# Session scores on a graph: two buffers for a one-hot of sorted chunks and its place in ScalarE's order, and a new split of the score tiles

### What does this kernel compute?

```python
N, D, B, L, NNZ = 12500, 128, 512, 50, 200000       # LAYERS = 2, W_K = 12.0
def spmm(h):                                         # adj_row is sorted
    return segment_sum(adj_val[:, None] * h[adj_col], adj_row, num_segments=N)
h = acc = E
for _ in range(2):
    h = l2norm(spmm(h)); acc = acc + h
items_emb = acc / 3
seq  = take_along_axis(items_emb[items], alias_inputs[..., None], axis=1)    # [B, L, D]
mask = (inputs != 0)[..., None]
hs   = sum(seq * mask, axis=1) / sum(mask, axis=1)
nh   = tanh(concat([pos, seq], -1) @ w1)
nh   = sigmoid(nh @ glu1_w.T + glu1_b + (hs @ glu2_w.T)[:, None, :])
sess = sum((nh @ w2 * mask) * seq, axis=1)
scores = (12 * l2norm(sess)) @ l2norm(items_emb).T                           # [B, N]
```

### Which lines change?

The one-hot buffer is doubled and used by the parity of the unit, and ScalarE makes the one-hot of unit u+1 ahead of its copy of the rows of unit u, within a period; from a period's last unit to the next period's first, both of even number, the order stays copy first. The constant AHEAD goes from 5 to 14: slots 9 to 12 take 3, 4, 3 and 4 tiles of the batch where they took 1, 1, 1 and 2, and 6 tiles instead of 15 are left for the 15 stages of the next batch.

```diff
-        oh = take(CU * P)
+        oh = take(2 * CU * P).rearrange("p (k c) -> p k c", k=2)
...
-        AHEAD = 5
+        AHEAD = 14
...
 # TensorE, block_rows(layer, i, u)
-  last = mm(brow_ps[at, c * D:(c + 1) * D], oh[:, c * P + j * TILE:c * P + (j + 1) * TILE],
+  last = mm(brow_ps[at, c * D:(c + 1) * D], oh[:, u % 2, c * P + j * TILE:c * P + (j + 1) * TILE],
             gnat_b[:, min(b % CH * LANES + j, BLK - 1), :], start=True, stop=True,
...
 # ScalarE, one_hots(layer, i, u)
-  nc.scalar.activation(oh[:, 0:n], dist[:, 0:n], ACT.Relu, bias=plus_one[:, 0:1], scale=-1.0
+  nc.scalar.activation(oh[:, u % 2, 0:n], dist[:, 0:n], ACT.Relu, bias=plus_one[:, 0:1], scale=-1.0
...
 # ScalarE, unit(layer, i, u, final)
                 if u + 1 < UNITS:
                     distances(layer, i, u + 1)
+                    one_hots(layer, i, u + 1)
                     copy_rows(layer, i, u)
-                    one_hots(layer, i, u + 1)
                 elif not final:
                     distances(layer, i + 1, 0)
                     copy_rows(layer, i, u)
                     one_hots(layer, i + 1, 0)
```

### What does the profiler show before the change?

One profiled execution on the slowest core, in us unless ns is written; L12 is line 12 of the kernel. 1 busy time (PEld: TensorE's weight loads), 2 busy tenths in 40 slices (PEclk: granted clock), 3 DMA queues, 4 the chain that ended last, 5 costly groups with the idle time before them and its releaser, 6 DMA issues.

```text
span 2945.7 us, 98841 instructions
## 1 busy us (share of the span) xinstructions
PE 2586.4 (88%) x36445; PEld 2126.0 (72%) x36446; DVE 2135.6 (72%) x7070; ACT 1667.7 (57%) x3638; POOL 2119.7 (72%) x2040
## 2 busy tenths in 40 slices
PE   3889999999999999997699999999999999847888
PEld 3677777777777777776478888887887888714444
DVE  6688888888888888885257777777776776525555
ACT  1355555555555555555067666676676766634554
POOL 6777777777777777773777777777777777557750
PEclk8799999999999999999599999999999999957999
DMA  6522111222112112121522222222222222211434
GB/s 139 68 51 54 50 50 50 54 51 54 50 49 53 50 51 52 50 51 38 147 55 75 62 62 69 62 69 69 61 69 62 69 69 62 56 48 52 138 123 175
DMA packets 185714, 200.28 MB, mean 68 GB/s; under 512 B 103512, under 2 KB 142386, under 8 KB 185234
## 3 DMA queue, kind: packets, MB, share of 16 engines
q0 software_dynamic: 65024, 133.10, 17.9%
q1 hardware_dynamic: 120210, 60.75, 7.5%
HBM read 155.19 MB, written 38.51 MB: 66 GB/s over the span
## 4 chain that ended last, share of the span: by engine, by line
PE 51%; POOL 14%; DVE 14%; issue 11%; ACT 8%; DMA 1%; DVEq 1%; SPq 0%; ACTq 0%; POOLq 0%
PE py L733 15%; POOL arena L632 14%; PE win L712 8%; PE win L745 7%; PE py L745 6%; DVE stages L1384 4%; PE pt L772 3%; ACT arena L1043 3%; PE pm L722 3%; DVE arena L1362 2%; DVE temps L1426 2%; PE py L933 2%; PE pt L924 2%; ACT stages L1037 1%; PE win L942 1%
## 5 line engine op out<-in xcount | busy, mean ns | idle before, releaser
L632 POOL DMA_INDIRECT arena<-in_L_rec_E,idx_ring x916 | 1045.7, 1142 | 311.3 <-issue 262.2
L632 POOL DMA_INDIRECT arena<-h_scratch,idx_ring x916 | 881.1, 962 | 319.3 <-issue 314.7
L1384 DVE TENSOR_SCALAR stages<-arena,stages 128x128 f32<-128x128 f32 x2700 | 767.7, 363 | 431.3 <-PE py L745 207.5
L733 PE MATMUL py<-gnat,arena 128*32 128x128 f32 x21600 | 762.4, 280 | 87.3 <-ACT arena L1043 74.0
L733 PEld LDWEIGHTS py<-gnat,arena 128*32 128x32 f32 x21600 | 555.3, 111 | 190.2 <-ACT arena L1043 133.6
L1030 ACT ACTIVATE arena<-pm,stages 128x512 f16<-128x512 f32 (+1 forms) x756 | 484.4, 641 | 230.0 <-PE pm L722 197.4
L745 PE MATMUL win<-stages 128*128 128x128 f32 x3600 | 550.1, 295 | 48.3 <-DVE stages L1384 47.1
L1037 ACT COPY stages<-py 128x512 f32<-128x512 f32 (+1 forms) x756 | 407.6, 539 | 296.2 <-PE py L733 228.8
L745 PEld LDWEIGHTS win<-stages 128*128 128x128 f32 x3600 | 453.2, 196 | 151.5 <-issue 125.1
L1362 DVE TENSOR_SCALAR arena<-arena 128x128 f32<-128x128 f32 x1840 | 498.8, 365 | 60.5 <-PE win L712 46.9
L1043 ACT ACTIVATE arena<-arena,stages 128x512 f32<-128x512 f16 (+1 forms) x756 | 513.0, 679 | 1.2 <-issue 1.2
(11 more groups left out here) (221 smaller groups left out, 2205.4 us busy)
## 6 DMA issues: line engine op xcount, KB each, us to landing
scores<-stages SPq DMA_DIRECT2D x24, 768.0 KB, 3.6
arena<-in_L_rec_E,idx_ring POOLq DMA_INDIRECT x916
arena<-h_scratch,idx_ring POOLq DMA_INDIRECT x916
h_scratch<-temps SPq DMA_DIRECT2D x24, 256.0 KB, 2.4
small<-in_L_rec_E SPq DMA_DIRECT2D x24, 256.0 KB
g_scratch<-temps SPq DMA_DIRECT2D x24, 256.0 KB
scores<-arena SPq DMA_DIRECT2D x8, 768.0 KB, 3.5
arena<-g_scratch,cidx POOLq DMA_INDIRECT x100, 2.5
```

The costliest lines, as they stand in the source:

```text
L632: nc.gpsimd.indirect_dma_start(dst, None, src, bass.IndirectOffsetOnAxis(ap=index, axis=0)).then_inc(s, 16)
L733: last = mm(brow_ps[at, c * D:(c + 1) * D], oh[:, c * P + j * TILE:c * P + (j + 1) * TILE], gnat_b[:, min(b % CH * LANES + j, BLK - 1), :] ...
L1384: v.tensor_scalar(bsel[:, u % 2, c, :], iota, brow[:, at], bval[:, at], ALU.is_equal, ALU.mult).then_inc(bsel_ready, 1)
```

### What were the times without the change?

| what | before |
|---|---|
| time, median of 3 runs | 2946.95 us (2946.82 to 2967.44) |
| the profiled execution | 2947.68 us, span 2945.7 us |
| TensorE matmul / weight load busy | 2586.4 us (88%) / 2126.0 us (72%) |
| VectorE, ScalarE, GpSimd busy | 2135.6 us (72%), 1667.7 us (57%), 2119.7 us (72%) |
| mean granted TensorE clock | 0.933 |
| first gather of layer 2 / last gather of batch 0's sessions | 1399.13 us / 2650.63 us |
| chain that ended last | PE 51%, POOL 14%, DVE 14%, issue 11%, ACT 8% |

### What was expected?

It took GpSimd's gathers to set almost the layers' pace and a TensorE-ScalarE chain to bound slots 9 to 12; 2947 - 12 (layers) + 7 (sessions) gave about 2941 us, range 2918 to 2962.

### Did it help?

Change in run time: +0.55%.

| what | before | after |
|---|---|---|
| time, median of 20 runs each | 2947.89 us | 2963.47 us |
| ratio to before, 95% interval | | 1.0055 (1.0042 to 1.0067) |
| the profiled execution | 2947.68 us, span 2945.7 us | 2967.19 us, span 2965.4 us |
| first gather of layer 2 | 1399.1 us | 1385.9 us |
| first gather of the sessions | 2593.1 us | 2581.4 us |

What follows compares the result with a forecast made beforehand.

Steps and rivals of the forecast that it cites:

- The layers, forecast at 12 us saved: Layers 1 and 2: shorter waits for indices and less TensorE lag at each layer's end save 12 us.
- GpSimd's gathers set the pace: Layers: gathers run at almost TensorE's pace, so the 74.0 us of one-hot waits before line 733 is not expected back.
- 1 us and 15 us of waits: GpSimd's index waits beyond 0.3 us each: about 1 us can go in layer 2, 15 us in layer 1.
- one or two at the end of each layer: End of each layer: one or two us saved as TensorE's lag behind the last gather shrinks.
- The added tiles, forecast at 0.8 us each and 22 us in all: Slots 9 to 12: nine added tiles a batch at 0.8 us each cost 7 us, 22 us in three batches.
- in the stages that lose them nine tiles give back at most 0.65 us each, 18 us in three batches, and about 15 us: Session stages losing tiles: at most 18 us back, about 15 us because VectorE is close behind in the last batch.
- its way to a faster end: Gap filled by tiles holds TensorE's clock up and layer 1 gives all: about 2920 us.
- The forecast's way to a slower kernel: Slots with four tiles on two banks: 1.26 us each, 34 us against 12 given back, layers keep gather pace: 2969 us.

Runs made afterwards that it cites:

- a second trace with fillers: Whole change with three filler matmuls in stages that lost a tile and before batch 0's eleven line 933 products: 2947.37 us, ratio 0.9984 to the kernel before.

### Why was the prediction wrong?

**The main cause of the measured outcome.** Moving 27 score tiles from the stages into slots 9 to 12 costs 20 us there, and the stages give nothing back, because TensorE's granted clock falls in them (0.97, 0.76 and 0.81 in the three batches where it was 1.00, 0.94 and 1.00). With the tiles moved alone the kernel took 2979.26 us against 2950.52. In its trace the slots take 20.1 us more than before and the stages that lost the tiles 7.7 us more. With the one-hot part alone the kernel took 2935.43 us, and the whole change, at 2963.47 us, lies 28.0 us above that. Of these, the slots account for some 20 to 22 us. The other 6 to 8 us are not placed: in the one trace of the whole change the stages that lost tiles took 0.2 us more than before, and batch 0's stages, which run ahead of the first moved tile, 12.5 us more at a lower clock.

**The layers, forecast at 12 us saved: right in size, and not where it was looked for.** The forecast said that GpSimd's gathers set the pace, so that of TensorE's 74 us of waits for the one-hot little would come back. Its own terms (1 us and 15 us of waits, and one or two at the end of each layer) add up to 18 to 20 us, and it gives no reason for taking 12. Line 733's idle time fell by 45.8 us, from 87.3 to 41.5, and the layers ended 11.7 us earlier. The one-hot part alone was worth 15 us (ratio 0.9949). The term itself was 15 us of GpSimd's waits for indices in layer 1, and those did not go. Beyond the 0.3 us that each gather has, they were 15.2 us before (32.3 less 57 times 0.3) and 16.2 us after (19.2 less 10 times 0.3). What shrank is the gathers: 1045.7 to 1032.6 us busy, 13.1 us. Of the layer's 916 gathers, 164 took over 1.1 us before and 151 after. The largest part of it stands beside one VectorE operation, the TENSOR_TENSOR of line 1409: the 17 gathers that overlap it by over 0.1 us took 1.40 us in mean before and 1.39 us with the tiles moved alone, but 0.96 us after and 0.95 us with the one-hot part alone, which is about 7 of the 13 us. So ScalarE's new order seems to have moved gathers off bad meetings with VectorE; no run tried that by itself, and the size of the forecast came out right by luck.

**The added tiles, forecast at 0.8 us each and 22 us in all: right.** The slots took 20.1 us more, 0.74 us a tile, and 0.84 us a tile behind batch 1, where the clock was 1.00 before and after (17.0 and 24.6 us). The changed kernel's timeline shows the mechanism in a slot of four tiles: TensorE makes two while ScalarE is at its tanh (line 1177), then waits 0.52 us for the first copy because there are two banks, and the quad's transposes (line 915) stand behind the last tile.

```profile
2802.01 1.14 ACT L1177 ACTIVATE arena<-pt,pw 128x128 f32<-128x128 f32 x4 [1.22 <-PE pt L924]
...
2802.46 0.38 PE L966 MATMUL win<-accT,selT 128*128 128x512 f16 x1
...
2803.03 1.10 ACT L1016 ACTIVATE stages<-win 128x512 f32<-128x512 f32 x2
2803.79 0.38 PE L966 MATMUL win<-accT,selT 128*128 128x512 f16 x1 [0.52 <-ACT stages L1016]
...
2804.43 0.38 PE L966 MATMUL win<-accT,selT 128*128 128x512 f16 x1
2804.64 1.24 ACT L1016 ACTIVATE stages<-win 128x512 f32<-128x512 f32 x2 [0.50 <-PE win L968]
...
2805.08 0.60 PE L915 MATMUL pt<-ident,arena 128*128 128x128 f32 x4
```

**The step that failed: "in the stages that lose them nine tiles give back at most 0.65 us each, 18 us in three batches, and about 15 us".** They gave back nothing: 152.0 us before and 152.2 after in the three batches, and 159.7 with the tiles moved alone. The 0.65 us was read from a stage at full clock, and the sum took it for granted that the clock would stay. At nearly full clock a give-back is there: batch 1 of the changed kernel, at 0.97, took 52.1 us instead of 55.9, or 0.42 us a tile. Where the clock fell, a batch lost it again and more: 63.4 us at 0.76 against 59.0 at 0.94. Three filler matmuls in seven of the nine emptied stages of each batch, TensorE's work of a tile without its copy, brought the three batches from 152.2 to 147.0 us and batch 2 from 63.4 to 55.0; in a second trace with fillers they took 147.1. The whole kernel went from 2963.47 to 2952.43 us, of which batch 0's changing clock may be a part. More work for TensorE made these stages shorter, which a bound by the amount of work can't do and a clock can.

The Trainium skill, in "TensorE: Matmul & The Clock Gate", Part 1: The HAM clock gate, says that "the default state is throttled, and activity releases the throttle". The trace agrees: with 21 matmuls added to batch 2's stages their granted clock was 0.97 where it had been 0.76. What the levels cost is seen in line 933, whose two 512-column f32 matmuls take 2.06 us in the stage with a granted clock of 0.50 and 1.10 us in the one at 1.00. In the same part, the Trainium skill says that the number of slow matmuls at a kernel's start is "run-variable". Here, in the middle of a kernel, batch 0's stages, with the same instructions and no filler, took 51.7, 52.5 and 53.8 us in the profiled executions of three kernels and 64.9 and 65.0 us in those of two others.

**The clock was in the forecast, with one half of its effect.** It named, as its way to a faster end, that tiles in the gap would hold the clock up. In slots 9 to 12 they did: 0.86, 1.00 and 1.00 where before it was 0.73, 1.00 and 0.91. That the stages would lose the clock by losing the same tiles was left out. It is the larger half, by an estimate from batch 1, where the clock was 1.00, or 0.97 in the stages after: three batches like it would pay 22.8 us in the slots and get 11.4 us back in the stages. So the clock was worth 2.7 us in the slots (20.1 measured) and cost 11.6 us in the stages (nothing given back).

**The range.** 2941 us with 2918 to 2962 missed 2963.47 us. The terms as they stand, 2947 - 12 + 7, make 2942. With a give-back of zero the sum is 2947 - 12 + 22, 2957 us; the remaining 6 us are of the size by which stages differ with their clock (7.7 us in the three batches with the tiles moved alone, 12.5 us in batch 0). The forecast's way to a slower kernel, 2969 us, came near the number by another path: it had a tile in the slots cost 1.26 us and 12 us come back in the stages, and a tile cost 0.74 us and nothing came back.

**What stays open.** How the 6 to 8 us beyond the slots split between batches 1 to 3 and batch 0 is not settled by one profiled execution of each kernel, since which batch falls differs: batches 0 and 2 most with the whole change, batch 1 with the tiles alone. Why batch 0's clock fell to 0.64 in two traces and only to 0.80 to 0.88 in the four others is open as well. Whether a bank more, which would take the third tile's wait away, makes the move pay was not tried.

### What carries over to other kernels?

Work taken off TensorE is worth its time at full clock only if the clock stays; read the granted clock of the stage that loses work as well as of the one that gains it, and give the sum a term for it. Before moving work into a "gap", ask what the gap waits for: here slots 9 to 12 were a chain of TensorE and ScalarE, and a moved tile of 0.65 us cost 0.74 us there. When two engines run at nearly the same pace, a wait taken off one is worth much less than its length: 46 us less idle before one matmul group bought 12 to 15 us.

### What did the runs show of the hardware that was not expected?

Added matmuls can shorten a stage: in batch 2, 21 more of them moved the granted clock from 0.76 to 0.97 and the time from 63.4 to 55.0 us.

Beside some of VectorE's operations a gather takes longer on GpSimd. In layer 1 of the kernel before:

```profile
887.22 0.94 POOL L632 DMA_INDIRECT arena<-in_L_rec_E,idx_ring  x1 [0.30 <-issue]
...
888.47 2.34 POOL L632 DMA_INDIRECT arena<-in_L_rec_E,idx_ring  x1 [0.31 <-issue]
888.63 1.37 DVE L1399 TENSOR_TENSOR temps<-gnat,arena 128x1176 f16<-128x1176 int32 x1
...
918.21 1.38 DVE L1426 TENSOR_TENSOR temps<-temps,pt 128x1176 f16<-128x1176 f16 x1
918.22 0.94 POOL L632 DMA_INDIRECT arena<-in_L_rec_E,idx_ring  x1 [0.30 <-issue]
```

The gather beside the 1.37 us operation took 1.40 us more than its neighbour, and the one beside an equally long operation of line 1426 took no more. Over the 916 gathers of that layer, by overlaps of more than 0.1 us, the 56 beside line 1399 took 1.94 us in mean, the 84 beside line 1426 0.94 us, and the 464 beside no TENSOR_TENSOR 0.95 us and none over 1.11. Line 1399 has both inputs in SBUF, line 1426 one of them in PSUM; their input types differ too (int32 and f16). Layer 2, which has no sort, has a mean of 962 ns where layer 1 has 1142. These are counts in traces; no run took an operation away.
